# Mixture of experts: first weights loaded per tile, as the stationary operand of the hidden layer

**Profile.** The page is one execution under the profiler, slowest core; times in us unless marked ns, Lnnn a source line. Parts: engine busy times, 40 slices in busy tenths (PEclk is TensorE's granted clock), DMA queues, the critical chain, the costliest instruction groups (busy, mean ns, idle before and its releaser), DMA issues.

```text
span 855.3 us, 20374 instructions
## 1 busy us (share of the span) xinstructions
PE 754.5 (88%) x6953; PEld 667.5 (78%) x6953; DVE 596.7 (70%) x1446; ACT 439.1 (51%) x1047; POOL 381.2 (45%) x515
## 2 busy tenths in 40 slices
PE   4999999999999961999993999999999999999533
PEld 4999999999999950676663998888888888888322
DVE  0467777767777747222221358999999999999893
ACT  1444554444454431222221567777777777776551
POOL 1434545445545542222204676666666666652000
PEclk8999999999999975899996899999999999999755
DMA  5365321000000422222210000000000000000000
GB/s 172 97 250 214 59 61 24 12 9 9 8 14 10 155 17 48 45 68 62 69 51 20 7 15 9 7 16 15 15 16 15 16 15 17 16 9 11 7 7 14
DMA packets 23983, 36.41 MB, mean 43 GB/s; under 512 B 10038, under 2 KB 21211, under 8 KB 23115
## 3 DMA queue, kind: packets, MB, share of 16 engines
q1 hardware_dynamic: 14474, 26.20, 10.8%
q0 software_dynamic: 5808, 5.63, 3.1%
q10 hardware_dynamic: 3600, 3.28, 1.1%
HBM read 27.21 MB, written 7.88 MB: 41 GB/s over the span
## 4 chain that ended last, share of the span: by engine, by line
PE 57%; DVE 24%; issue 11%; DMA 4%; ACT 2%; POOL 1%; SPq 1%; DVEq 0%; ACTq 0%; POOLq 0%
PE bank_h L1494 5%; PE bank_d L1494 4%; PE bank_f L1468 4%; PE bank_e L1468 4%; PE bank_b L1456 4%; PE bank_g L1479 4%; PE bank_e L1649 3%; PE bank_c L1505 3%; PE bank_c L1667 3%; PE bank_c L1445 3%; PE bank_f L1649 2%; DVE diff L908 2%; PE bank_d L1667 2%; DVE w L1207 2%; PE bank_a L1445 2%
## 5 line engine op out<-in xcount | busy, mean ns | idle before, releaser
L466 POOL TENSOR_TENSOR qbd<-qt,consts_f 128x560 f32<-128x560 f32 x128 | 163.8, 1286 | 186.2 <-PE bank_e L1468 94.9
L615 ACT ACTIVATE pt<-bank_g 69x448 f32<-69x448 f32 x128 | 69.3, 541 | 35.5 <-PE bank_h L1479 34.1
L609 ACT ACTIVATE prob<-diff 112x345 f32<-112x345 f32 x128 | 62.0, 485 | 38.7 <-DVE diff L908 38.7
L1494 PE MATMUL bank_h<-values,pt 69*69 69x68 f32 x1024 | 74.5, 226 | 2.2 <-ACT pt L624 2.2
L1468 PEld LDWEIGHTS bank_e<-kt,qbd 128*112 128x112 f32 x640 | 71.7, 179 | 1.4
L1494 PEld LDWEIGHTS bank_d<-values,pt 69*69 69x69 f32 x1024 | 70.5, 143 | 2.2
L1468 PEld LDWEIGHTS bank_f<-kt,qbd 128*112 128x112 f32 x640 | 72.1, 180 | 0.0
L1494 PEld LDWEIGHTS bank_h<-values,pt 69*69 69x69 f32 x1024 | 70.0, 142 | 2.6 <-ACT pt L615 2.5
L1479 PE MATMUL bank_g<-consts_f,prob 112*69 112x112 f32 x512 | 71.9, 263 | 0.0
L1494 PE MATMUL bank_d<-values,pt 69*69 69x68 f32 x1024 | 71.8, 226 | 0.0
L1468 PE MATMUL bank_f<-kt,qbd 128*112 128x69 f32 x640 | 71.7, 260 | 0.0
(11 more groups left out here) (208 smaller groups left out, 1877.3 us busy)
## 6 DMA issues: line engine op xcount, KB each, us to landing
w<-in_w SPq DMA_DIRECT2D x2, 4096.0 KB, 14.4
patches<-in_patches SPq DMA_DIRECT2D x16, 222.0 KB, 2.6
expert_results<-prob ACTq DMA_DIRECT2D x25, 128.0 KB, 1.9
expert_rows<-x SPq DMA_DIRECT2D x16, 138.0 KB
out<-h SPq DMA_DIRECT2D x16, 138.0 KB
f_raw<-in_f SPq DMA_DIRECT2D x2, 1024.0 KB, 8.5
patches<-in_b SPq DMA_DIRECT2D x1, 2048.0 KB, 9.6
wqkv<-in_wqkv SPq DMA_DIRECT2D x2, 768.0 KB
```

The costliest lines, as they stand in the source:

```text
L466: pool.tensor_tensor(qbd[u % 2][:], q.broadcast_to([128, NG, HPB, QG]), head_mask.unsqueeze(1).unsqueeze(3).broadcast_to([128, NG, HPB, QG ...
L609: act.activation(prob[u % 2][:], diff[u % 2][:], ACT.Exp, scale=DH ** -0.5).then_inc(S["prob_made"], 1)
L615: act.activation(pt[u % 2][:, :, 0:4, :].rearrange("t h g q -> t g h q"), banks["g"][0:T, 0:4 * SR].rearrange("t (g h q) -> t g h q", g=4, ...
L1494: ins = mm(heads_out[b][:, hd * (DH + 1):(hd + 1 + AHEAD) * (DH + 1)], pt[u % 2][:, i, :, :].rearrange("k g q -> k (g q)")[:, 0:T], values ...
```

**Old kernel.**

- median of 3 runs: 857.08 us (856.58 to 857.84)
- profiled execution: 857.1 us, its span 855.3 us
- PE busy: 754.5 us (88%)
- PEld busy: 667.5 us (78%)
- DVE, ACT, POOL busy: 596.7, 439.1, 381.2 us
- mean granted TensorE clock: 0.932 of full

**Reference program.**

```
tokens = layernorm(h).reshape(-1, 256)                       # 2208 tokens
expert = argmax(softmax(tokens @ Wr + br))
hid    = relu(einsum('td,edh->teh', tokens, W1) + b1)        # 256 -> 512
y      = einsum('teh,ehd->ted', hid, W2) + b2                # 512 -> 256
h      = h + y[token, expert[token]] * max_prob
```

**Modification.**

`w1` no longer comes whole during layer 0. SP loads the 512 KB of one tile's expert into one of four slots, four tiles ahead; a slot is loaded again when the hidden matmul that read it is done. The loads stand in SP's queue between the loads of the token lists, which now also run four tiles ahead instead of being issued all at once. The hidden matmul swaps its operands: 128 x 128 blocks of `w1` are stationary, the turned tokens stream past, and the bank holds units on partitions. So `turn_hidden` goes, ACT's ReLU reads `hpre` directly, and `b1` becomes one value per partition and block, broadcast along the tokens (16 KB loaded instead of 2048 KB).

```diff
+W1_SLOTS = 4
+TOKENS_AHEAD = 4
...
-        b1 = patches[:, 0:E * HID].rearrange("p (e n) -> p e n", e=E)
-        b2 = patches[:, E * HID:E * (HID + D)].rearrange("p (e n) -> p e n", e=E)
+        b1 = sb("b1", [128, E, HC])
+        b2 = patches[:, 0:E * D].rearrange("p (e n) -> p e n", e=E)
...
-            sp.dma_start(w1[:], a["w1"]).then_inc(expert_w_in, 16)
...
-            sp.dma_start(patches[:, 0:E * HID], a["b1"].partition_broadcast(128)).then_inc(expert_w_in, 16)
+            sp.dma_start(b1[:], a["b1"]).then_inc(expert_w_in, 16)
...
+            sp.wait_ge(tables_made, 1)
+            sp.wait_ge(table_chain, 9)
+            def load_w1(t):
+                e = sp.value_load(expert_i[0:1, bass.ds(t, 1)], min_val=0, max_val=E - 1)
+                wait(sp, hid_made, t - W1_SLOTS + 1)
+                sp.dma_start(w1[:, t % W1_SLOTS, :, :],
+                             a["w1"][:, bass.ds(e, 1), :, :].rearrange("p e c n -> p (e c) n")).then_inc(w1_loaded[t % W1_SLOTS], 16)
...
+            for t in range(2):
+                load_w1(t)
             sp.wait_ge(rows_listed, 32 * PAIRS)
-            sp.wait_ge(tables_made, 1)
...
-            steps(sp, TPAIRS, 0, tokens_of)
+            for t in range(TOKENS_AHEAD):
+                tokens_of(t)
+            for t in range(2, W1_SLOTS):
+                load_w1(t)
+            for t in range(TILES):
+                if t + TOKENS_AHEAD < TILES:
+                    tokens_of(t + TOKENS_AHEAD)
+                if t + W1_SLOTS < TILES:
+                    load_w1(t + W1_SLOTS)
...
             def move_hidden(t, k):
-                wait(act, hid_turned, t + 1)
+                wait(act, hid_biased, t + 1)
                 wait(act, y_made, t - 1)
-                act.activation(ht[k], banks["gh"[k]][:, 0:HID], ACT.Relu).then_inc(hid_moved, 1)
+                act.activation(ht[k], hpre[k].rearrange("p c t -> p (c t)"), ACT.Relu).then_inc(hid_moved, 1)
...
                 wait(dve, hid_made, t + 1)
-                wait(dve, hid_turned, t - 1)
-                dve.tensor_tensor(hpre[k], banks["ef"[k]][:, 0:HID], b1[:, bass.ds(e, 1), :].rearrange("p e n -> p (e n)"),
+                wait(dve, hid_moved, t - 1)
+                dve.tensor_tensor(hpre[k], banks["ef"[k]][:, 0:HID].rearrange("p (c t) -> p c t", c=HC),
+                                  b1[:, bass.ds(e, 1), :].rearrange("p e c -> p c e").broadcast_to([128, HC, 128]),
                                   ALU.add).then_inc(hid_biased, 1)
...
             def hidden(t, k):
-                e = expert(t)
+                wait(pe, w1_loaded[t % W1_SLOTS], 16 * (t // W1_SLOTS + 1))
                 wait(pe, tile_moved, t + 1)
                 wait(pe, hid_biased, t - 1)
-                for c in range(KC):
-                    ins = mm(banks["ef"[k]][:, 0:HID], xgt[k][:, c * 128:(c + 1) * 128],
-                             w1[:, bass.ds(e, 1), c, :].rearrange("p e n -> p (e n)"), start=c == 0, stop=c == KC - 1)
+                for j in range(HC):
+                    for c in range(KC):
+                        ins = mm(banks["ef"[k]][:, j * 128:(j + 1) * 128],
+                                 w1[:, t % W1_SLOTS, c, j * 128:(j + 1) * 128],
+                                 xgt[k][:, c * 128:(c + 1) * 128], start=c == 0, stop=c == KC - 1)
                 ins.then_inc(hid_made, 1)
-            def turn_hidden(t, k):
-                wait(pe, hid_biased, t + 1)
-                wait(pe, hid_moved, t - 1)
-                for c in range(HC):
-                    ins = nc.tensor.transpose(banks["gh"[k]][:, c * 128:(c + 1) * 128], hpre[k][:, c * 128:(c + 1) * 128], ident)
-                ins.then_inc(hid_turned, 1)
```

More of the change, by code:

```diff
@@ L260, in program @@
         ysb = [t[:, 0:D] for t in prob_t]
-        hpre = [t[:].rearrange("p g h q -> p (g h q)")[:, 0:HID] for t in qbd]
+        hpre = [t[:].rearrange("p g h q -> p (g h q)")[:, 0:HID].rearrange("p (c t) -> p c t", c=HC) for t in qbd]
         ht = [t[:, 0:HID] for t in pt_t]
@@ L327, in program @@
         hid_biased = sem("hid_biased")
-        hid_turned = sem("hid_turned")
         hid_moved = sem("hid_moved")
+        w1_loaded = [sem(f"w1_loaded{k}") for k in range(W1_SLOTS)]
         y_made = sem("y_made")
@@ L414, in _ @@
             sp.wait_ge(embedded, PAIRS)
[L415 to L416 removed]
+            sp.dma_start(b1[:], a["b1"]).then_inc(expert_w_in, 16)
+            sp.dma_start(patches[:, 0:E * D], a["b2"].partition_broadcast(128)).then_inc(expert_w_in, 16)
             store_tokens(PAIRS - 2)
@@ L420, in _, with tokens_of @@
             sp.dma_start(wqkv[:], a["wqkv1"]).then_inc(attn1_w_in, 16)
-            sp.wait_ge(rows_listed, 32 * PAIRS)
-            sp.wait_ge(tables_made, 1)
[L426 to L431, removed]
-            steps(sp, TPAIRS, 0, tokens_of)
+            sp.wait_ge(tables_made, 1)
[5 more added lines that the diff above has]
+                             a["w1"][:, bass.ds(e, 1), :, :].rearrange("p e c n -> p (e c) n")).then_inc(w1_loaded[t % W1_SLOTS], 16)
+            def tokens_of(t):
+                p, k = t // 2, t % 2
+                at = sp.value_load(start_i[0:1, bass.ds(t, 1)], min_val=0, max_val=NO_LIST)
+                wait(sp, tokens_in[k], 16 * p)
+                sp.dma_start(tile_tokens[:, bass.ds(t, 1)], lists[bass.ds(at, 128), :]).then_inc(tokens_in[k], 16)
+            for t in range(2):
+                load_w1(t)
+            sp.wait_ge(rows_listed, 32 * PAIRS)
+            for t in range(TOKENS_AHEAD):
[7 more added lines that the diff above has]
+                    load_w1(t + W1_SLOTS)
             def store_rows(p):
@@ L444, in _ @@
             sp.wait_ge(text_in, 16 * PAIRS)
-            sp.wait_ge(expert_w_in, 16 * 4)
+            sp.wait_ge(expert_w_in, 16 * 3)
         @block.gpsimd
@@ L1118, in _ @@
             dve.tensor_tensor(o_bias1[:], banks["d"][0:T, 0:D], o_bias1[:], ALU.add).then_inc(o_bias_made, 1)
-            dve.wait_ge(expert_w_in, 16 * 4)
+            dve.wait_ge(expert_w_in, 16 * 3)
             def expert(t):
@@ L1629, in _ @@
             ins.then_inc(v_rows_projected, 1)
-            pe.wait_ge(expert_w_in, 16 * 4)
+            pe.wait_ge(expert_w_in, 16 * 3)
             pe.wait_ge(tables_made, 1)
@@ L1678, in tiles @@
                     result(2 * (s - 2) + 1, 1)
[L1679 to L1682, removed]
+                if live(s, 1, TPAIRS) and in_tiles(s - 1, 1):
+                    hidden(2 * (s - 1) + 1, 1)
                 if live(s, 0, TPAIRS):
@@ L1686, in tiles @@
                     result(2 * (s - 1), 0)
-                    if in_tiles(s - 1, 1):
-                        turn_hidden(2 * (s - 1) + 1, 1)
             steps(pe, TPAIRS, 2, tiles)
@@ L1901, in laid_out @@
         "w2": np.ascontiguousarray(f(x["L0_ffn_W2"]).reshape(E, HC, 128, D).transpose(2, 0, 1, 3)),
-        "b1": f(x["L0_ffn_b1"]).reshape(-1), "b2": f(x["L0_ffn_b2"]).reshape(-1),
+        "b1": np.ascontiguousarray(f(x["L0_ffn_b1"]).reshape(E, HC, 128).transpose(2, 0, 1)), "b2": f(x["L0_ffn_b2"]).reshape(-1),
         "f1": chunks(f(x["L1_ffn_w1"]).T),
```

**Outcome.** Faster: a run takes 0.85% less time than it did.

The changed kernel takes 850.43 us (median of 7 runs, 846.49 to 853.99) against 857.08 before (7 runs, 855.75 to 861.17): ratio 0.9915, 95% interval 0.9891 to 0.9939. It is faster by 6.65 us, inside the stated range; the forecast was 10.3. The profiled execution took 851.59 us, its span 849.8 against 855.3.

The account below looks back on a forecast made before the run. PE was taken to bound the expert stage without gaps. Turns -10.1, swapped matmul +0.9, start -0.7, end -1.2 and entry +0.8 sum to -10.3, so 857.1 becomes 846.8 us; range 844.0 to 850.8.

Parts of the forecast that it names:

- PE bounds the stage, turns are worth 0.44 each: Expert stage, tiles 1 to 23: PE has no gaps, so dropping four transposes of 0.44 us per tile takes 10.1 us off.
- The middle: Steady tiles of the expert stage: 10.1 us off for the turns, 0.9 on for the swapped matmul; forecast difference -9.2.
- the end: Last tile of the expert stage: bias and ReLU run under the result before them, so PE's wait goes, 1.2 us off.
- I take 0.110: 16 x 0.110 = 1.76: Swapped hidden matmul: sixteen instructions at 0.110 us make 1.76, 0.04 more than now, 0.9 us on over 23 tiles.
- The rule of the Trainium skill: Hidden matmul, rival: 81 ns per matmul where columns take 56, so 2.50 us each, kernel about 864; within a 0.05 case.
- I take 0.8: Stage entry: the first weight loads delay the first token list by 0.8 us; bounds nothing to 4.2.
- The sign that I had named for it: Stage entry: the first turn later than 341.08 by more than 1 us would show the entry forecast wrong.
- The rival built on it: Stage entry: first token list waits behind 1 MB of weights at f_raw's rate, 3.4 us more, 850.2; chance 0.14.
- 0.7 us off: Start of the stage: hidden(1) starts near 347.1 instead of 347.76, turn_hidden(0) included; bounds 1.0 off to nothing.
- Loads hidden in the steady part: Steady tiles: a 512 KB load takes 1.8 to 4.3 us and has 13 us of cover, so it costs nothing.
- Nothing in layer 0 or behind the stage: Layer 0 and the span after the expert stage: no change, 0 us; layer 1 only starts earlier.

Follow-up runs that it names:

- the second one: The changed kernel run and profiled again with no edit; 847.32 us (6 runs), ratio 0.9918 to the kernel before.
- the copy: Against the changed kernel: w1 loaded whole in layer 0, DVE copies each tile's expert into a slot, no loads in the stage; 848.75 us, ratio 0.9907.
- the loads alone: Against the kernel before: w1 loaded per tile in four slots, operands and turns as before; 857.31 us (12 runs), ratio 1.0024.
- early loads: Against the changed kernel: SP's first two weight loads wait only for expert_i, not start_i, so go some 2.5 us earlier; 847.87 us, ratio 0.9913.

**Why the prediction was right, and what it mis-sized.**

- **PE bounds the stage, turns are worth 0.44 each: right.** The middle gave 8.55 of the 9.2 us forecast, the end 1.32 where 1.2 was forecast.
- **"I take 0.110: 16 x 0.110 = 1.76": nearly.** It is 1.78, 0.111 per instruction, the queries' 0.121 scaled to 128 columns, which I had worked out and then replaced by the transposes' 0.110. The missing 0.02 is 0.5 us over the stage. Loads shown as 190 ns hide under matmuls every 111. The rule of the Trainium skill that I had set against it (TensorE: Matmul & The Clock Gate, Back-to-back issue gap) would have given an estimated 0.156; the measured 0.111 does not show that surcharge.
- **"I take 0.8" for the entry: the mis-sized step.** It was 2.65 us in the profile and 1.5 in the second one. The sign that I had named for it came: the first turn at 345.05, more than 1 us later than 341.08. I weighed the two speeds by how idle the DMA engines were before; f_raw's 8.5 us for the same 1024 KB was nearer than w's rate, as the two loads were in 9.9 us after the first issue. The rival built on it gave 850.2 against 850.43 measured, but that is luck: it put 4.2 us on the entry, which took 2.65, and the late clock, which it did not have, made up for it. Nor is its mechanism, a list behind weights in one queue, the one: from a free queue the list is almost as late, 4.08 us. And the part that the gather gave back, 1.09 us, was not in the sum.
- **"0.7 us off" at the start: the other one.** I took the clock's rise as given at the place where the trace of before had it (0.50 up to 346, 1.00 from 347). In the profiled run it came near 355, ten microseconds after the first turn, and cost 1.44 instead of giving 0.7, outside the bounds that I gave (1.0 off to nothing); in the second profile of the same kernel the stretch gave 1.2. The loads are not needed for a late clock: the copy has it without them. Whether the swap makes it likelier stays open: of the nine profiles with the swap and without extra matmuls five have hidden(1) in 2.0 to 2.1 us and four in 3.75, and the two without the swap have the clock up by then. What sets it stays open, too.
- **Loads hidden in the steady part: right.** They take 3.9 us, between the 1.8 and 4.3 that I had named, and list and gather 3.3 and 3.7, all inside the cover; the loads alone leave the period at 4.10. With the loads doubled it is the gather that comes late first, not the weights.
- **Nothing in layer 0 or behind the stage: not refuted.** What moved there, +1.32 and -1.04, lies where the change has no row, as far as the chains show.

So the time lay in the range by the steady part, and near its edge mainly by two terms at the start of the stage that were too small. The range's upper end, 850.8, is 0.4 us above the median; the profiled execution, 851.59, lies outside it.

**What to carry to other kernels.**

When an engine is gapless in a stage, work taken from it pays in full, and the price of the replacement can be read from a row of the same shape; the risk sits at the stage's entry, where the first transfer, not the steady rate, is on the path. A load that is issued early "to be out of the way" can still share the DMA engines with the small transfer that everything waits for, whichever queue issues either. And where an engine with a variable clock waits before a stage, the gain of a few microseconds can be hidden or doubled by when the clock rises, so compare several executions, or keep the engine busy through the wait.

**What was not expected of the hardware.**

The clock of PE rose from half to full 4 and 10 us after the first turn in two executions of the same kernel. It stayed at full through 340 to 344 with PE idle and was at half from 345, as the first turn came. With the early loads, the first weights of the stage moved at 25 GB/s from 332 to 335 us and then at 283 and 398; in between POOL's scatter had landed, at 333.37, and SP had issued the first list, at 334.12. The 1024 KB loads in layer 0 take 7.5 to 9.0 us with the change, where 4096 KB take 14.8. What holds their first part was not found.
